# A graph layer's mixed 128x128 matrices, turned by DMA transposes instead of by TensorE

**Profile.** The page is one execution under the profiler, slowest core; times in us unless marked ns, Lnnn a source line. Parts: engine busy times, 40 slices in busy tenths (PEclk is TensorE's granted clock), DMA queues, the critical chain, the costliest instruction groups (busy, mean ns, idle before and its releaser), DMA issues.

```text
span 1068.5 us, 19143 instructions
## 1 busy us (share of the span) xinstructions
PE 960.4 (90%) x6772; PEld 538.5 (50%) x6772; DVE 782.4 (73%) x1701; ACT 604.8 (57%) x1047; POOL 235.1 (22%) x239
## 2 busy tenths in 40 slices
PE   3799899455779999999999999999999999999994
PEld 1355456332435555555555555555555555555552
DVE  6878856999854667767786776777777687777666
ACT  6677675998245455545555555554555555555421
POOL 2455555001311211211121121112112111111100
PEclk9999999867689999999999999999999999999997
DMA  7333630000011111322222232223223222322202
GB/s 255 107 116 119 238 118 1 1 1 0 1 39 31 21 21 51 79 69 61 65 68 76 60 85 65 61 65 82 63 65 84 60 63 64 83 65 53 82 1 79
DMA packets 98834, 72.62 MB, mean 68 GB/s; under 512 B 71988, under 2 KB 72116, under 8 KB 98740
## 3 DMA queue, kind: packets, MB, share of 16 engines
q1 hardware_dynamic: 98740, 71.39, 23.4%
HBM read 37.81 MB, written 16.78 MB: 51 GB/s over the span
## 4 chain that ended last, share of the span: by engine, by line
PE 66%; DVE 3%; issue 1%; ACT 0%; DMA 0%; POOL 0%; DVEq 0%
PE bank L1280 22%; PE bank L1281 21%; PE bank L1282 21%; PE bank L1464 3%; DVE arena L1134 1%; DVE xr L1253 0%; ACT arena L748 0%; DMA arena<-arena 0%; DVE arena L1143 0%; DVE arena L1161 0%; DVE arena L1228 0%; DVE arena L1216 0%; DVE xr L1140 0%; DVE arena L1229 0%; DVE arena L1213 0%
## 5 line engine op out<-in xcount | busy, mean ns | idle before, releaser
L422 POOL TENSOR_TENSOR arena<-arena 128x512 f16<-128x512 f32 x64 | 84.4, 1319 | 539.1 <-ACT arena L567 458.1
L1280 PE MATMUL bank<-arena 128*128 128x128 f16 (+2 forms) x832 | 195.2, 258 | 7.7 <-DVE arena L1134 5.1
L1281 PE MATMUL bank<-arena 128*128 128x128 f16 (+2 forms) x832 | 194.9, 258 | 0.0
L1282 PE MATMUL bank<-arena 128*128 128x128 f16 (+2 forms) x832 | 190.8, 258 | 0.0
L1134 DVE SCALAR_TENSOR_TENSOR arena<-bank,arena 128x512 f16<-128x512 f32 x128 | 88.0, 688 | 75.6 <-ACT arena L748 75.6
L748 ACT ACTIVATE arena<-bank 128x512 f16<-128x512 f32 x128 | 76.3, 596 | 109.9 <-PE bank L1282 109.7
L1280 PEld LDWEIGHTS bank<-arena 128*128 128x128 f16 x832 | 81.7, 98 | 54.3 <-issue 14.9
L1281 PEld LDWEIGHTS bank<-arena 128*128 128x128 f16 x832 | 81.8, 98 | 36.1 <-issue 1.1
L1280 PE MATMUL bank<-an_hi,arena 128*128 128x512 f16 x244 | 93.6, 384 | 6.4 <-issue 4.0
L1280 PE MATMUL bank<-wvo_hi,arena 128*128 128x512 f16 x256 | 97.5, 381 | 0.2 <-DMA arena<-arena 0.2
L1281 PE MATMUL bank<-wvo_lo,arena 128*128 128x512 f16 x256 | 97.4, 380 | 0.0
(11 more groups left out here) (254 smaller groups left out, 2183.7 us busy)
## 6 DMA issues: line engine op xcount, KB each, us to landing
xr<-in_x SPq DMA_DIRECT2D x19, 1024.0 KB, 5.4
out_x<-xr SPq DMA_DIRECT2D x64, 256.0 KB, 3.1
xr<-in_x SPq DMA_DIRECT2D x48, 256.0 KB, 3.1
arena<-arena SPq DMA_TRANSPOSE x128, 2.5
xr<-in_x SPq DMA_DIRECT2D x2, 512.0 KB, 4.2
raw<-in_L_gnn_W_lang SPq DMA_DIRECT2D x1, 1024.0 KB, 7.7
raw<-in_L_gnn_W_grav SPq DMA_DIRECT2D x1, 1024.0 KB, 10.2
raw<-in_L_gnn_W_V SPq DMA_DIRECT2D x1, 1024.0 KB, 13.1
```

The source lines that it names most:

```text
L422: gp.tensor_tensor(h_lo[j % 2], hf[j % 2], h_hi[j % 2], ALU.subtract).then_inc(hlo_ok, 1)
L1280: mm(out_, lh, rh, start=start, stop=False, **kw)
L1281: mm(out_, lh, rl_, start=False, stop=False, **kw)
L1282: return mm(out_, ll, rh, start=False, stop=stop, **kw)
```

**Old kernel.**

| | before |
|---|---|
| median of 3 runs, us | 1068.06 (1067.83 to 1068.07) |
| profiled execution: time, span, us | 1070.46, 1068.5 |
| PE, DVE, ACT, POOL busy in the span | 90%, 73%, 57%, 22% |
| from 430 to 1045 us: PE busy of 615.00 us | 607.77 |
| the same stretch: DVE, ACT busy, us | 446.71, 322.81 |
| the same stretch: granted TensorE clock | 1.00 |
| DMA transposes (128, for h1): issue to landing | median 2.5 us |
| the same: time on SyncE's queue for one | 1.19 us |

**Task.**

```python
z_l = h @ W_lang.T ; z_g = h @ W_grav.T ; v = h @ W_V.T
A_l = maximum(zn @ zn.T, 0) * not_eye              # zn: z_l by its row norms
A_g = exp(-d2 / (2 sigma^2)) * not_eye             # d2: squared distances of z_g
K_l = row_stochastic_causal(A_l) ; K_g = row_stochastic_causal(A_g)
K = w_l * K_l + (1 - w_l) * K_g                    # 128 x 128 for each tile
out = (K @ v) @ W_O.T
x = x + out
```

**Modification.**

`kl` is rounded where it lies: ScalarE copies it to `k_hi` (f16) at the start of slot 3, VectorE writes `k_lo = kl - k_hi`, ahead of the slot's `low_xw`, and SyncE issues one DMA transpose for each of the two, of 128x512 f16. The four TensorE transposes of `kl` are gone, and the K @ v products wait for the DMA instead. All four f16 tiles lie in `raw[0]`, whose weights are no longer needed then.

```diff
+            def transpose_k(g):
+
+                wait(sp, o_mm, (g - 1) * G)
+                sp.wait_ge(khi_ok, g)
+                sp.dma_start_transpose(per_tile(kt_hi), k_hi).then_inc(k_turned, 16)
+                sp.wait_ge(klo_ok, g)
+                sp.dma_start_transpose(per_tile(kt_lo), k_lo).then_inc(k_turned, 16)
...
                     if stored >= 0:
                         store(stored)
+                    if g and j == 3:
+                        transpose_k(g)
...
+                    if C and j == 3:
+                        act.wait_ge(mix, g * 7)
+                        wait(act, k_turned, 32 * (g - 1))
+                        sc.copy(k_hi, kl.rearrange("p j m -> p (j m)")).then_inc(khi_ok, 1)
                     b = g * G + j + FIRST
                     A = b < B
                     if A and j == G - 1:
...
-                    if C and j == 3:
-                        act.wait_ge(kt_mm, g)
-                        wait(act, o_mm, (g - 1) * G)
-                        sc.copy(kt_hi, SB[:]).then_inc(kthi_ok, 1)
...
+                    if C and j == 3:
+                        dve.wait_ge(khi_ok, g)
+                        wait(dve, k_turned, 32 * (g - 1))
+                        ve.tensor_tensor(k_lo, kl.rearrange("p j m -> p (j m)"), k_hi, ALU.subtract).then_inc(klo_ok, 1)
                     if A and j == G - 1:
                         low_xw(b, b % G)
...
-                    if C and j == 3:
-                        dve.wait_ge(kthi_ok, g)
-                        ve.tensor_tensor(kt_lo, SB[:], kt_hi, ALU.subtract).then_inc(ktlo_ok, 1)
                     if b - 1 < B:
                         low_h1(b - 1)
...
-                    if C and j == 3:
-                        pe.wait_ge(mix, g * 7)
-                        turn(SB, kl).then_inc(kt_mm, 1)
...
                 if C:
-                    pe.wait_ge(kthi_ok, g)
-                    pe.wait_ge(ktlo_ok, g)
+                    pe.wait_ge(k_turned, 32 * g)
```

More of the change, by code:

```diff
@@ L173, in adj_layers @@
         yl, yg, zg, gl, kl, kg, diag = [per_tile(carve("two", N)) for _ in range(7)]
-        kt_hi = carve("two", N // 2, F16)
-        kt_lo = carve("two", N // 2, F16)
+        kt_hi, kt_lo = [raw[0][:, 2 + i, :].bitcast(F16)[:, 0:N] for i in range(2)]
+        k_hi, k_lo = [raw[0][:, i, :].bitcast(F16)[:, 0:N] for i in range(2)]
         diag_l = carve("two", G)
@@ L266, in adj_layers @@
         yl_ok, yg_ok, dgl1, dgl2, nrm_ok, rnorm_ok, dgg1, dgg2, z_ok = map(sem, ("yl_ok", "yg_ok", "dgl1", "dgl2", "nrm_ok", "rnorm_ok", "dgg1", "dgg2", "z_ok"))
-        ylt_mm, zt_mm, bt_mm, kt_mm, sym_ok, b_ok, d_ok, e_ok = map(sem, ("ylt_mm", "zt_mm", "bt_mm", "kt_mm", "sym_ok", "b_ok", "d_ok", "e_ok"))
-        cl_ok, sl_ok, cg_ok, sg_ok, den_ok, mix, kthi_ok, ktlo_ok, o_mm, o_ok = map(sem, ("cl_ok", "sl_ok", "cg_ok", "sg_ok", "den_ok", "mix", "kthi_ok", "ktlo_ok", "o_mm", "o_ok"))
+        ylt_mm, zt_mm, bt_mm, k_turned, sym_ok, b_ok, d_ok, e_ok = map(sem, ("ylt_mm", "zt_mm", "bt_mm", "k_turned", "sym_ok", "b_ok", "d_ok", "e_ok"))
+        cl_ok, sl_ok, cg_ok, sg_ok, den_ok, mix, khi_ok, klo_ok, o_mm, o_ok = map(sem, ("cl_ok", "sl_ok", "cg_ok", "sg_ok", "den_ok", "mix", "khi_ok", "klo_ok", "o_mm", "o_ok"))
         def x_tile(b):
@@ L1205, in step2 @@
                         dve.wait_ge(bt_mm, g)
-                        wait(dve, kt_mm, g - 1)
                         ve.tensor_tensor(kl, per_tile((SB if A else TB)[:]), every_tile(mask[:]), ALU.mult).then_inc(cl_ok, 1)
```

**After the run.** The edit cost 1.2% of the run time.

| | before | after |
|---|---|---|
| median, us | 1067.94 (1067.70 to 1068.07, 4 runs) | 1080.81 (1079.74 to 1081.28, 4 runs) |
| ratio, 95% interval | | 1.0119 [1.0102, 1.0137] |
| profiled execution: time, span, us | 1070.46, 1068.5 | 1080.90, 1078.9 |
| PE, DVE, ACT busy in the span | 90%, 73%, 57% | 88%, 72%, 56% |

The kernel became 12.9 us slower; by the interval of the ratio the loss lies between 10.9 and 14.6 us. The two spans differ by 10.4 us only, because the profiled execution of before took 2.5 us more than its median. Most of that excess lies before group 1: `product_an` in slot 3 of group 1 starts at 399.67 us before and at 398.09 after, and from 280 to 320 us the granted clock was 0.71 there and 0.78 here. So the two are compared from group 1 on.

A forecast was written before the change was run, and what follows sets the result against it. It took TensorE to bound the second part (busy 607.77 of 615.00 us), with `product_an` waiting for VectorE's `low_xw`. Sum: 1068.1 + 7.8 (13 groups) + 1.9 (last step) + 0.3, about 1078 us, range 1073.5 to 1082.

The forecast's parts named there:

- The main cause: Slot 3: the low part of K on VectorE ahead of `low_xw` starts `product_an` 0.6 us later in each of 13 groups.
- The removed transposes brought nothing in the groups: Slot 3: TensorE's four transposes lie in the shadow of the wait for `low_xw`, so removing them brings nothing there.
- The strongest other outcome: Idle before `product_an` is TensorE's own restart, VectorE has slack: 15 groups save 0.44 to 0.7 us; about 1062 us; faster: 0.06.
- The last step: Bare end: from 2.6 us to 4.4 to 4.6 before the first K product, by copy and DMA transposes, +1.9 us.
- DMA hidden in the groups: Steady groups: both transposes land near 914 us, before the K products at about 915.7, so the DMA is hidden.
- 13 groups for the 0.6 us: Groups with `product_an` in slot 3: each starts it 0.6 us later, with no later idle to absorb it, +7.8 us.
- groups 14 and 15 together at 0 to +0.5 us: Groups without `product_an` in slot 3 and with longer waits: put at 0 to +0.5 us.
- the 3.4 us of idle: TensorE's idle before `product_an` in the kernel before, read as 13 groups times 0.27 us.

**Why the prediction was right.**

It said 1078 us, 10 us slower; the kernel took 1080.81 us, 12.9 us more. The mechanism was the predicted one. Most of the difference, 2.3 us, is a clock that the prediction had no term for, and it was the width of its range (to 1082 us) that took this in.

- **The main cause.** In slot 3 the first layer's large product (`product_an`) waits for VectorE's `low_xw`, which writes the low f16 part of its operand. The change put VectorE's new subtraction for the low part of K, 0.69 us long, ahead of it. So `product_an` starts 0.60 us later in each of the groups 1 to 13: the period of a group went from 46.49 to 47.09 us, and with group 14 the loss is 8.2 us together. The prediction named this step and its 0.6 us. It is shown from both sides: the kernel before with one more VectorE operation at that place, and no DMA transpose of K, took 1077.91 us against 1069.59, at a period of 47.09 us; the changed kernel without the subtraction, but with both DMA transposes, took 1070.75 against 1069.31, at a period of 46.48 us.
- **The removed transposes brought nothing in the groups.** As predicted, TensorE's four transposes of K lay in the shadow of the same wait. Before, 0.44 us of transposes and 0.27 us of idle stood ahead of `product_an`; with the transposes left out of the kernel before, it was 0.71 us of idle, and the whole kernel gained 1.1 us, which is what they cost in the last step, where nothing hides them (2.66 us from the finished K to its first product with them, 1.48 without).
- **The strongest other outcome,** about 1062 us, because this idle was TensorE's own restart and each group would save 0.44 us or more, fell with the same run: without the transposes a group took 46.49 us, as before.
- **The last step,** which has only the work on K, so that the longer way by the DMA lies bare. Predicted +1.9 us, measured +1.84. The copy on ScalarE took 0.63 us, the first transpose held the queue for 1.19, and the second landed 2.50 us after its issue.
- **DMA hidden in the groups.** Right: both transposes were predicted to land 1.7 us before the K products. The second was issued at 915.33 us and, at 2.50 us, was there 2.1 us before they started at 919.91.
- **What was too small.** I took 13 groups for the 0.6 us and put groups 14 and 15 together at 0 to +0.5 us. Group 14 has the subtraction ahead of its next VectorE steps too, and lost 0.61 us. There TensorE idled 2.26 us, and 0.6 us after that it ran 3.5 us at a granted clock of 0.51 (1.2 GHz), which cost 1.7 us. I had no term for the clock, there or at the end, where 0.50 instead of 0.62 cost another 0.6 us. Group 15 lost 0.3 us to a DMA wait. With these terms the sum is 12.6 us, for 12.9 measured. One reading was off without harm: the 3.4 us of idle are 12 waits, one of them of 0.45 us, and not 13 of 0.27; all 13 groups have the wait, the first one ahead of the stretch that was summed.

The place of the subtraction is the cause, and not the work as such: with every operation of the change in place, but `low_xw` ahead of the subtraction and in the gap in which VectorE waits for GpSimd, the kernel took 1066.28 us against 1069.31 before, ratio 0.9971. That the DMA transposes gain anything over TensorE's in this order is not shown, since the kernel before was not run in it.

**What to carry to other kernels.**

A bottleneck engine can be 99% busy, as here, and still have a wait in every group; work removed right in front of that wait brings nothing. Find what that wait ends on, and look at what a change puts ahead of it in the program order of the other engine: here 0.69 us on a VectorE that was only 73% busy cost 0.60 us of TensorE in every group. When work moves to an engine with gaps, put it behind the operation that others wait for. A gap is not always free: one step earlier, inside VectorE's wait for GpSimd, the same subtraction slowed the GpSimd operation itself and still cost 0.40 us a group.

**What was not expected of the hardware.**

- A GpSimd operation on one column took 0.55 us alone. It took 0.95 us when a VectorE operation whose two inputs lie in SBUF had started 0.15 us before it, and 0.55 us when the one that had started 0.16 us before it reads PSUM and SBUF.
- The granted clock fell to half for 3.5 us behind group 14 in the changed kernel (2.26 us of idle) and in the one with the low part moved a step earlier (2.05 us; 0.52 in a stretch of 3.5 us), and stayed at 1.00 after 1.21, 1.65 and 1.82 us. But with `low_xw` first, 2.27 us of idle left it at 1.00. In the two kernels where it fell, TensorE had also idled 1.31 and 1.11 us in every group before; in that last one it had idled 0.14. Each of these is one profiled execution. What decides it stays open.
